# Expert weights kept in SBUF, copied per pair by VectorE, with the pair pipeline re-spaced

## The edit

All first weights are loaded once, 4 MB, into `w1_s`; ahead of each pair VectorE copies the pair's two weights from there into one of two small buffers `wx` (`tile_W`). Row loads move from ScalarE's queue to SyncE's, eight pairs ahead; `tile_E` moves from VectorE to ScalarE. The loops over rounds are written out. The first product runs two pairs ahead of the second instead of one, the transposes four instead of three. The side work is cut into steps, one beside each pair; `pick_weights` goes into the first batch of attention and `sums` into the other three. Several scratch tiles share the memory of others to make room.

```diff
+T_AHEAD, W_AHEAD, H_AHEAD, HW_AHEAD = 4, 3, 2, 1
+        w1_s = sb("w1_s", [P, E * 2 * D])
-        wx = sb("wx", [P, U, 2 * D])
+        wx = probT[:, 1, :].rearrange("p (s i n) -> p s i n", s=2, i=2)
 # SyncE
+            sp.dma_start(w1_s[:], w1).then_inc(tables_loaded, 16)
-            def load_weights(q):
-                for u, e in ((2 * q, e0_reg[q]), (2 * q + 1, e1_reg[q])):
-                    sp.dma_start(wx[:, u, :], w1[bass.ds(sp.snap(e, min_val=0, max_val=E - 1), 1), :, :]
-                                 .rearrange("a p n -> (a p) n")).then_inc(weights_in[q], 16)
+            for n in range(NP):
+                load_rows(n)
             sp.wait_ge(cleared, 16 * 4)
+            for n in range(PAIRS):
+                if is_pair(n + NP):
+                    load_rows(n + NP)
+                if n % 2 and n >= 5:
+                    keep((n - 5) // 2)
+                if n % 2 and n >= 9:
+                    landed((n - 9) // 2)
 # TensorE
+            def tile_H(n):
+                upto(pe, xg_done, n + 1)
+                upto(pe, wx_done, 2 * n + 2)
+                upto(pe, l_done, 2 * n - 2)
                 for i in range(2):
                     for w in range(2):
                         at = 512 + 256 * i + P * w
-                        last = pe.matmul(big[:, pair % 2, at:at + P], wx[:, 2 * pair + i, P * w:P * w + P],
-                                         xgT[:, pair % 2, P * i:P * i + P], start=True, stop=True)
+                        last = pe.matmul(big[:, n % 2, at:at + P], wx[:, n % 2, i, P * w:P * w + P],
+                                         xgT[:, n % 2, P * i:P * i + P], start=True, stop=True)
                 last.then_inc(h_ps, 1)
-                if in_pairs(it, q, 1):
-                    tile_H(it, q, 1)
-                if in_pairs(it, q, 3):
-                    tile_T(it, q, 3)
-                if in_pairs(it, q, 0):
-                    tile_Y(it, q)
+            for n in range(-T_AHEAD, PAIRS):
+                if is_pair(n + H_AHEAD):
+                    tile_H(n + H_AHEAD)
+                if is_pair(n + T_AHEAD):
+                    tile_T(n + T_AHEAD)
+                if is_pair(n):
+                    tile_Y(n)
 # ScalarE
+            for n in range(-T_AHEAD, PAIRS):
+                if is_pair(n + HW_AHEAD):
+                    tile_S(n + HW_AHEAD)
+                if is_pair(n + T_AHEAD):
+                    tile_X(n + T_AHEAD)
+                if is_pair(n):
+                    tile_E(n)
 # VectorE
+            def tile_G(n):
+                s = n % 2
+                upto(dve, sl_done, n - 1)
+                upto(dve, hw_done, n - 1)
+                dve.wait_ge(h_ps, n + 1)
...
+            def tile_W(n):
+                upto(dve, h_ps, n - 1)
+                for i in range(2):
+                    e = dve.snap(e_reg[n // NP % 2][i][n % NP], min_val=0, max_val=E - 1)
+                    dve.tensor_copy(wx[:, n % 2, i, :], w1_s[:, bass.ds(e * (2 * D), 2 * D)]).then_inc(wx_done, 1)
-                for q in range(NP):
-                    if it + q > 0:
-                        tile_HW(it, q - 1)
-                    tile_G(it, q, 0, e0_reg[q], e1_reg[q])
-                    if it * NP + q > 1:
-                        tile_E(it * NP + q - 2)
-            pairs(0)
-            place(0)
-            place(1)
-            pairs(1)
...
+            for n in range(-T_AHEAD, PAIRS):
+                if is_pair(n + H_AHEAD):
+                    tile_G(n + H_AHEAD)
+                if is_pair(n + W_AHEAD):
+                    tile_W(n + W_AHEAD)
+                if is_pair(n + HW_AHEAD):
+                    tile_HW(n + HW_AHEAD)
+                if n >= 0 and n % NP in (1, 3) and n + NP < PAIRS:
+                    load_experts(n % NP // 2, n // NP + 1)
+                aside(n)
-            pick_weights(3)
-            sums(0, 3)
             row_max(0, 0)
             row_max(0, 1)
+            for c in range(BATCHES):
+                attend(c, c + 1 if c + 1 < BATCHES else None)
```

More of the change, by code:

```diff
@@ L194, in layer @@
         vs_pad = sb("vs_pad", [P, P])
-        wx = sb("wx", [P, U, 2 * D])
         xg = sb("xg", [P, U, D])
         ye = sb("ye", [P, U, D])
+        rank_e = qT[:].rearrange("p (j e) -> p j e", e=E)
+        one_row, row_step = kT[:, 0:BLOCKS], kT[:, BLOCKS:2 * BLOCKS]
+        start_row = kT[:, 2 * BLOCKS:3 * BLOCKS + 1]
+        v_flat = v[:].rearrange("p j d -> p (j d)")
+        through = v_flat[:, 0:BLOCKS].rearrange("p (h e) -> p h e", e=E)
+        fresh = v_flat[:, BLOCKS:2 * BLOCKS].rearrange("p (h e) -> p h e", e=E)
+        hollow = v_flat[:, 2 * BLOCKS:3 * BLOCKS].rearrange("p (h e) -> p h e", e=E).bitcast(I32)
+        hit = probT[:, 1, 0:BT * E].rearrange("p (j e) -> p j e", e=E)
+        slot = probT[:, 1, BT * E:2 * BT * E].rearrange("p (j e) -> p j e", e=E)
+        full = probT[:, 1, 2 * BT * E:2 * BT * E + BLOCKS + E].rearrange("p (h e) -> p h e", e=E)
         xgT = prob[:, 0, 0:512].rearrange("p (s n) -> p s n", s=2)
@@ L216, in plan_of @@
         def plan_of(column, first, n):
[L219 to L222, removed]
+            first = first + column * P
+            return plan_row[0:1, first:first + n]
         E0, E1, ROW0, ROW1, NEED = range(PLAN_COLS)
@@ L258, in layer @@
         rows_in = [sem(f"rows_in{q}") for q in range(NP)]
-        weights_in = [sem(f"weights_in{q}") for q in range(NP)]
         xg_ps, xg_done, h_ps, g_done = sem("xg_ps"), sem("xg_done"), sem("h_ps"), sem("g_done")
+        wx_done = sem("wx_done")
         l_done, sl_done, hw_done = sem("l_done"), sem("sl_done"), sem("hw_done")
@@ L267, in layer @@
         stored = sem("stored")
-        NCONST, NTABLES = 10, 2
+        NCONST, NTABLES = 10, 3
         block = ctx.enter_context(nc.Block())
-        def head_start(eng, n, *sems):
-            for s in sems:
-                eng.sem_inc(s, n)
         def upto(eng, s, n):
@@ L279, in upto, with is_pair @@
                 eng.wait_ge(s, n)
-        def tile_upto(eng, s, n):
-            if not isinstance(n, int) or n > 0:
-                eng.wait_ge(s, n + HS)
         def bcast(ap, shape):
             return ap.broadcast_to(shape)
-        def in_pairs(it, q, ahead):
-            return not isinstance(it, int) or 0 <= it * NP + q + ahead < PAIRS
+        def is_pair(n):
+            return 0 <= n < PAIRS
         def pad_rows_behind(eng, e0, e1):
@@ L365, in landed @@
[L365 to L376, removed]
+            sp.wait_ge(plan_back, 2)
@@ new lines, in _, with load_rows @@
+            sp.sem_inc(tiles_done, U)
+            row0_reg = [sp.alloc_register(f"row0_reg{n}") for n in range(NP)]
+            row1_reg = [sp.alloc_register(f"row1_reg{n}") for n in range(NP)]
+            need_reg = [sp.alloc_register(f"need_reg{n}") for n in range(NP)]
+            half_reg = sp.alloc_register("half_reg")
+            def load_rows(n):
+                pair = n % NP
+                if pair == 0:
+                    sp.reg_load(row0_reg, plan_of(ROW0, n, NP))
+                    sp.reg_load(row1_reg, plan_of(ROW1, n, NP))
+                    sp.reg_load(need_reg, plan_of(NEED, n, NP))
+                sp.reg_alu(half_reg, need_reg[pair], 1, ALU.max)
+                upto(sp, xg_ps, n - NP + 1)
+                sp.wait_ge(dispatched, half_reg)
+                for u, row in ((2 * pair, row0_reg[pair]), (2 * pair + 1, row1_reg[pair])):
+                    sp.dma_start(xg[:, u, :], slots_v[bass.ds(sp.snap(row, min_val=0, max_val=BLOCKS_END), 1), :, :]
+                                 .rearrange("b p d -> (b p) d")).then_inc(rows_in[pair], 16)
@@ new lines, in _, with keep, landed @@
+            ys_v = ys.rearrange("(t p) d -> p t d", p=P)
+            def keep(k):
+                g = k % GROUPS
+                sp.wait_ge(y_done, 2 * k + 2)
+                sp.dma_start(ys_v[:, 4 * k:4 * k + 4, :], ye[:, 4 * g:4 * g + 4, :]).then_inc(kept[g], 16)
+            def landed(k):
+                sp.wait_ge(kept[k % GROUPS], 16 * (k // GROUPS) + 16)
+                sp.sem_inc(tiles_done, 4)
+            for n in range(NP):
+                load_rows(n)
+            sp.wait_ge(cleared, 16 * 4)
@@ L378, in _ @@
+            for n in range(PAIRS):
[5 more added lines that the diff above has]
+                    landed((n - 9) // 2)
+            for k in range((PAIRS - 4) // 2, PAIRS // 2):
+                keep(k)
+            for k in range((PAIRS - 8) // 2, PAIRS // 2):
+                landed(k)
             out_v = out.rearrange("(i p) d -> p i d", p=P)
@@ L676, in _, with load_experts, expert, tile_T @@
             ranks(3)
[L679 to L685, removed]
+            e_reg = [[[pe.alloc_register(f"pe_e{i}_{s}_{n}") for n in range(NP)] for i in range(2)] for s in range(2)]
+            def load_experts(i, rnd):
+                pe.reg_load(e_reg[rnd % 2][i], plan_of(E0 + i, rnd * NP, NP))
+            def expert(n, i):
```

(275 more changed lines are left out.)

99 lines of the change are left out of this document (15 added, 84 removed).

## The computation

```python
x  = layernorm(x)                      # 4 x 1024 x 128
# attention, one head: q, k, v = x@w + b; key positions <= query + 1 are masked out
attn = softmax(where(col <= row + 1, -1e9, q @ k.T / sqrt(128))) @ v @ wo + bo
t  = rmsnorm(x) * norm_scale
g  = t @ gate_w.T + gate_b
vals, idx = top_k(g, 4);  w = softmax(vals)
h1 = t @ w1[e].T + b1[e]               # 128 -> 256, gate and linear columns interleaved
h  = min(glu, 7) * sigmoid(1.702 * min(glu, 7)) * (clip(lin, -7, 7) + 1)
y  = sum over the 4 experts e of w[e] * (h @ w2[e].T + b2[e])
out = x + attn + y
```

## The kernel as it stood

| what | value |
|---|---|
| time, median of 3 | 472.26 us |
| profiled execution: time, span | 476.23 us, 474.3 us |
| busy TensorE / VectorE / ScalarE / GpSimd | 347.4 / 315.0 / 183.0 / 253.1 us |
| first product (L698), 8 records a pair | 102.3 us busy |
| second product (L708), 4 records a pair | 62.5 us busy, 49.3 us idle ahead of it |
| transposes (L687), 2 records a pair | 35.2 us busy |
| clamps (L1331, L1333), 4 a pair | 109.8 us busy, 54.8 us idle ahead of them |
| weight loads wx | 160 of 128 KB |
| mean granted TensorE clock | 0.844 |

### One profiled run, no edit

One profiled execution on the slowest core, in us unless ns is written; L12 is line 12 of the kernel. 1 busy time (PEld: TensorE's weight loads), 2 busy tenths in 40 slices (PEclk: granted clock), 3 DMA queues, 4 the chain that ended last, 5 costly groups with the idle time before them and its releaser, 6 DMA issues. The chain is left out here.

```text
span 474.3 us, 9563 instructions
## 1 busy us (share of the span) xinstructions
PE 347.4 (73%) x2213; PEld 289.0 (61%) x2214; DVE 315.0 (66%) x1145; ACT 183.0 (39%) x417; POOL 253.1 (53%) x283
## 2 busy tenths in 40 slices
PE   4538623692846877969684948488999998998983
PEld 3437612581846776857674847474685784885872
DVE  5886583288595966868495967697455456556464
ACT  1676435331321335524241413134534544544530
POOL 3067777777777777000477177773777277720000
PEclk9665757586795989879797959798999999999995
DMA  6999377365683979657695859652111011102120
GB/s 183 397 406 355 100 213 239 101 204 174 184 277 108 301 225 302 204 171 218 182 268 182 248 157 257 204 162 61 55 54 51 18 50 51 56 24 68 29 61 22
DMA packets 95245, 78.50 MB, mean 166 GB/s; under 512 B 11714, under 2 KB 85859, under 8 KB 95075
## 3 DMA queue, kind: packets, MB, share of 16 engines
q1 hardware_dynamic: 61666, 49.71, 33.2%
q0 software_dynamic: 8192, 16.79, 11.3%
q10 hardware_dynamic: 25344, 11.55, 8.8%
HBM read 44.39 MB, written 33.62 MB: 164 GB/s over the span
## 5 line engine op out<-in xcount | busy, mean ns | idle before, releaser
L445 POOL DMA_INDIRECT slots<-tt,pos x128 | 125.0, 977 | 59.1 <-issue 37.0
L698 PE MATMUL big<-prob,wx 128*128 128x128 f32 x640 | 102.3, 311 | 15.1 <-issue 12.6
L464 POOL DMA_INDIRECT tt<-ys,back x64 | 62.7, 979 | 77.0 <-issue 65.7
L698 PEld LDWEIGHTS big<-prob,wx 128*128 128x128 f32 x640 | 92.4, 222 | 18.4 <-issue 15.3
L708 PE MATMUL mid<-w_s,probT 128*128 x320 | 62.5, 325 | 49.3 <-DVE probT L1341 49.0
L1331 DVE TENSOR_SCALAR prob<-big,b_s 128x128 f32<-128x128 f32 x160 | 55.2, 345 | 54.6 <-PE big L698 53.2
L708 PEld LDWEIGHTS mid<-w_s,probT 128*128 128x128 f32 x320 | 49.1, 220 | 61.4 <-issue 59.5
L890 ACT ACTIVATE prob<-big,bias_s 128x256 f32<-128x256 f32 x80 | 37.9, 475 | 107.6 <-PE big L687 91.3
L464 POOL DMA_INDIRECT fetched_s<-ys,back x64 | 61.0, 953 | 28.2 <-issue 27.6
L896 ACT ACTIVATE prob<-prob 128x256 f32<-128x256 f32 x80 | 33.3, 416 | 59.7 <-DVE prob L1331 58.2
L1333 DVE TENSOR_SCALAR prob<-big,b_s 128x128 f32<-128x128 f32 x160 | 54.6, 341 | 0.2
(11 more groups left out here) (199 smaller groups left out, 443.4 us busy)
## 6 DMA issues: line engine op xcount, KB each, us to landing
wx<-w SPq DMA_DIRECT2D x160, 128.0 KB
ys<-fetched_s SPq DMA_DIRECT2D x4, 2560.0 KB, 21.0
xg<-slots ACTq DMA_DIRECT2D x160, 64.0 KB, 2.6
ys<-ye SPq DMA_DIRECT2D x40, 256.0 KB, 3.7
xs<-x SPq DMA_DIRECT2D x4, 512.0 KB, 4.7
w_s<-w SPq DMA_DIRECT2D x1, 2048.0 KB, 10.1
slots<-tt,pos POOLq DMA_INDIRECT x128, 6.6
out<-xs SPq DMA_DIRECT2D x8, 256.0 KB, 2.3
```

The costliest lines, as they stand in the source:

```text
L445: pool.indirect_dma_start(slots, bass.IndirectOffsetOnAxis(pos[:, n:n + 1], 0), tt[:, n // K, :], None).then_inc(scattered[h], 16)
L464: pool.indirect_dma_start(fetched_row(4 * i + j), None, ys, bass.IndirectOffsetOnAxis(back[:, n:n + 1], 0))\
L698: last = pe.matmul(big[:, pair % 2, at:at + P], wx[:, 2 * pair + i, P * w:P * w + P], xgT[:, pair % 2, P * i:P * i + P], start=True, stop= ...
```

## Timing with the edit

Slower: a run takes 3.6% more time than it did.

| | before | after |
|---|---|---|
| median time (3 and 4 runs; before in the runs beside it 472.11 us) | 472.26 us | 488.82 us (488.64 to 490.41) |
| ratio, 95% interval | | 1.036 (1.032 to 1.040): slower |
| profiled execution: time, span | 476.23, 474.3 us | 490.41, 488.6 us |
| busy TensorE / VectorE / ScalarE / GpSimd | 347.4 / 315.0 / 183.0 / 253.1 us | 326.8 / 319.1 / 210.9 / 256.7 us |
| mean granted TensorE clock | 0.844 | 0.914 |

A forecast was written before the change was run, and what follows sets the result against it. A new loop of product, clamps and copy, run one after another once a pair, was taken to bound the pairs: 3.06 us each, 19 us more than before; with 2 us for the clock and attention unchanged, 493 us, range 470 to 516.

The forecast's parts named there:

- The price of the turn: Expert pairs: first product to clamp 1.32 us, four clamps 1.04, two copies 0.55, VectorE back to TensorE 0.15; sum 3.06.
- The 80 pairs: Expert-pair stage after the change: 3.06 us a pair, 245 us for 80, 19 us more than before.
- The stage before: Expert-pair stage before the change: 2.75 and 2.9 us a pair from two 20 us stretches, about 226 us.
- No net gain: Attention: starts sooner without weight picking ahead of it, but ends with two sums behind the last product; no net gain.
- The loss to the clock: Expert pairs: TensorE 70% busy, granted clock 0.83 in stretches about that full; slower first product lengthens the loop, 2 us added.
- VectorE's side work fits beside the pairs: Expert pairs: VectorE's side work mostly fits into its idle microsecond while the first product runs.
- The way to faster: Expert pairs: handing over costs less, a pair falls to TensorE's 2.2 us, stage 176 us, kernel 422; faster by over 1% 0.16.
- the sum: Whole kernel: 19 us more for the pairs, 2 us for the clock, no net gain in attention; 493 us.

## Review

### Why the prediction was right

The kernel became slower, 488.82 us against 472.11 us (ratio 1.036, 1.032 to 1.040); 493 us had been forecast, within 470 to 516, and slower with a chance of 0.76.

**The main cause is VectorE's order.** It clamps pair n and only then copies the weights of pair n+1, so the first product of n+1 waits for the clamps of n, which wait for the first product of n. The trace shows the turn of this loop as 3.02 us a pair where a steady pair before took about 2.0 us and, pauses included, 2.94 us. With the copy moved ahead of the clamps and nothing else changed, the kernel took 430.22 us (0.910 of before, 0.903 to 0.917), 58.6 us less than after the change; with the copy moved behind one more instruction, 515.31 us in one run, with 0.33 us more in each turn. The amount of work on VectorE is the same in all three, so it is not the copying that costs, but where it waits.

**The price of the turn, forecast from four parts as 3.06 us a pair, was right at 3.02.** Measured: 1.38 (forecast 1.32) from product to clamp, 1.05 (1.04) for the clamps, 0.48 (0.55) for the copies, 0.11 (0.15) back. The copies had been an estimate between 0.5 and 0.8 us; from SBUF a 128x256 float32 copy took 301 ns, where one of the same size out of PSUM took 413 ns before the change. The Trainium skill, "VectorE: DVE Perf Modes", sections "The perf-mode tier table" and "Why PSUM operands drop a tier", gives float32 copies within SBUF twice the pace and ones that touch PSUM not; the trace agrees in the direction, 301 against 413 ns, a ratio of 1.4. The 80 pairs, forecast at 245 us, took 249.8; of these, 4.8 us lie behind the start of the last first product.

**The stage before had been taken too short.** From two stretches with 7.3 and 6.9 pairs in 20 us the pairs of before were put at 226 us; by their first and last records they took 235.15, from 87.62 us on and not from about 100. That made the loss in the pairs 19 us in the forecast and 14.7 in the trace. Two 20 us stretches did not stand for the stage, which had long pauses elsewhere; in this one of before, TensorE was busy for 1.55 us of 10:

```profile
110.00:120.00 10.00, 1.55 (x5) 1.27 (x6) 6.59 (x32) 0.42 (x1) 7.56 (x9) 0.55 0.38 117
```

The forecast also missed that the pairs start 5.4 us earlier after the change; no run shows why they do.

**"No net gain" in attention was wrong.** The forecast let attention start sooner, with the weight picking gone from ahead of it, and set that against two sums behind the last product. Attention does start sooner after the pairs, by 1.6 us, but not because of the picking: before, VectorE waited 2.23 us for TensorE ahead of the first row maximum. The projection of TensorE in that stretch, before and after, shows the difference:

```profile
322.77 5.46 PE L554 MATMUL big<-xnT,wqkv_s 128*128 128x512 f32 x8 [0.71 <-DVE ye L1348]
...
332.08 3.92 PE L549 MATMUL big<-xnT,wqkv_s 128*128 128x512 f32 x8 [0.66 <-ACT ye L887]
```

The granted clock was 0.72 from 322 to 328 us before and 1.00 from 332 to 338 us after. Attention itself takes 6.6 us longer. The weight picking, in instructions of 1.2 us, stands between row maxima for which ScalarE and TensorE wait (the first batch takes 36.8 us from row maximum to row maximum, 34.0 before); the second takes 36.0 us, 34.7 before; and two sums of together 2.3 us stand behind the last attention row. With picking and sums put back to where they cost nothing, attention took 139.2 us, as before, and the kernel 481.21 us. The remaining loss is then that of the pairs.

**The loss to the clock, 2 us, came elsewhere than forecast.** TensorE was taken as 70% busy, at a granted clock of 0.83. In the steady turns it was 57 to 60% busy (11.4 and 11.9 us of 20) and the clock was 1.00, so nothing was lost there. The first four turns, from 82 to 98 us, took 3.83 to 3.97 us each, some 3.5 us more than four steady ones; the granted clock was 0.52 there, and the first product took 2.05 us in place of 1.13:

```profile
82.26 2.05 PE L697 MATMUL big<-prob,probT 128*128 128x128 f32 x8 [4.30 <-DVE probT L1323]
...
86.15 2.05 PE L697 MATMUL big<-prob,probT 128*128 128x128 f32 x8 [1.41 <-DVE probT L1323]
```

The kernel before started its pairs at a low clock too (0.57 from 80 to 100 us).

**That VectorE's side work fits beside the pairs was right.** A step of 1.22 us left the turn at 3.01 us, as this one of after shows, and with the picking added there as well the pairs took 248.3 us.

```profile
231.97 1.13 PE L697 MATMUL big<-prob,probT 128*128 128x128 f32 x8 [1.22 <-issue]
...
232.12 1.22 DVE L1206 TENSOR_TENSOR comb<-lg,member 128x1024 f32<-128x1024 f32 x1
...
234.98 1.13 PE L697 MATMUL big<-prob,probT 128*128 128x128 f32 x8 [1.22 <-issue]
```

**The way to faster that was named**, that handing over costs less and the pair falls to TensorE's 2.2 us, 422 us in all, **did not come about**, but it lay close: handing over costs what the rows said, and it is the order that has to change. With the copy ahead of the clamps the kernel took 430.22 us and the pair fell to 1.87 us where rows were there, so the 2.2 us put down to TensorE alone was too much. That kernel is held up next by rows not yet scattered: SyncE waits 45.5 us for GpSimd. No run here shows what it would be worth to take stores and row loads off one queue.

**That the sum came within 5 us is in part luck.** The forecast added 19 us for the pairs and 2 us for the clock. In the traces the pairs lost 14.7 us, and two parts that were not foreseen nearly cancel: 6.6 us lost in attention, 5.4 us gained ahead of the pairs. That the kernel became slower does not hang on this: with picking and sums put back it still took 481.21 us, 1.023 of before (1.014 to 1.032).

### What to carry to other kernels

When work is pipelined over engines that keep program order, follow each value once around: from an instruction through every wait, and through what stands ahead in the same queue, until you come back to that instruction for the next item. The sum of starts along that way is a floor for the time of an item, however idle the engines are; a producer for the next item has to stand ahead of the wait for the current one. Side work belongs into an engine's idle time inside such a turn, not between steps for which the busiest engine waits.

### What was not expected of the hardware

A long pause cost TensorE its clock here, and many short ones did not. Windows of before, around a pause for side work:

```profile
204.00:208.00 4.00, 0.44 (x3) 0.33 (x2) 3.74 (x8) 0.47 (x1) 0.00 (x0) 0.82 0.85 257
208.00:212.00 4.00, 3.39 (x15) 2.64 (x15) 1.27 (x5) 0.42 (x1) 0.00 (x0) 0.50 0.34 99
```

TensorE was busy for 0.44 us of four; then the clock stood at 0.50, the lower of its two levels (1.2 of 2.4 GHz), and a pair's first product took 2.07 us in place of 1.07. After the change every window of 20 us from 100 to 340 us shows 1.00, though TensorE idled about 1.2 us ahead of most first products and was busy for only 11 to 14 us of 20. The Trainium skill, "TensorE: Matmul & The Clock Gate", section "HAM oscillation — how this bites in real kernels", describes a kernel whose clock drops at each long wait between groups of matmuls; the trace of before agrees, with 0.50 behind that pause. That cutting the side work into steps gave TensorE its clock back, and is a part of the change that worked, fits these windows; no run puts the blocks back alone, so it is not shown.
